# Attention with a Kronecker-built FFN on one core's 4096 rows: late x tiles turned by DMA, weight turns spread, last value projection and last values moved

**Profile.** One profiled execution on the slowest core, in us unless ns is written; L12 is line 12 of the kernel. 1 busy time (PEld: TensorE's weight loads), 2 busy tenths in 40 slices (PEclk: granted clock), 3 DMA queues, 4 the chain that ended last, 5 costly groups with the idle time before them and its releaser, 6 DMA issues.

```text
span 1319.6 us, 16878 instructions; the slowest of 8 cores (1316.0 to 1319.6 us)
## 1 busy us (share of the span) xinstructions
PE 1283.7 (97%) x6259; PEld 601.8 (46%) x6382; DVE 538.3 (41%) x871; ACT 342.5 (26%) x475; POOL 168.9 (13%) x119
## 2 busy tenths in 40 slices
PE   5999999899999999999999999999999999999998
PEld 3455554344444444444444444444444444444443
DVE  2454585334333333333343324432444144414441
ACT  2445244221321122212222222222122211232111
POOL 2231024111111111111111101110111011101110
PEclk8999999999999999999999999999999999999999
DMA  9693034032213221332023302231222222322222
GB/s 132 143 216 119 1 113 113 1 64 64 65 52 77 64 64 35 82 76 65 33 66 83 76 33 65 67 82 44 64 64 67 61 65 64 64 65 65 64 64 64
DMA packets 153440, 94.47 MB, mean 72 GB/s; under 512 B 135416, under 2 KB 137488, under 8 KB 153360
## 3 DMA queue, kind: packets, MB, share of 16 engines
q1 hardware_dynamic: 148016, 85.00, 25.6%
q0 software_dynamic: 5344, 8.39, 4.4%
HBM read 51.43 MB, written 16.78 MB: 52 GB/s over the span
## 4 chain that ended last, share of the span: by engine, by line
PE 96%; DMA 2%; issue 1%; DVE 1%; ACT 0%; POOL 0%; DVEq 0%; POOLq 0%; ACTq 0%; SPq 0%
PE ring L766 33%; PE po L808 32%; PE ring L653 8%; PE po L636 4%; PE pf L636 4%; PE pf L793 2%; PE pf L779 2%; PE pf L786 2%; PE ring L608 2%; PE po L688 1%; PE pf L743 1%; DMA V<-W 1%; PE pf L688 1%; PE po L833 1%; PE po L743 1%
## 5 line engine op out<-in xcount | busy, mean ns | idle before, releaser
L766 PE MATMUL ring<-XT,GT 128*128 128x512 bf16 x2008 | 447.8, 381 | 6.7 <-ACT Et L593 4.4
L808 PE MATMUL po<-V,ET 128*128 128x512 bf16 x1942 | 435.5, 379 | 2.2
L766 PEld LDWEIGHTS ring<-XT,GT 128*128 128x128 bf16 x2048 | 201.0, 98 | 248.4 <-issue 8.7
L808 PEld LDWEIGHTS po<-V,ET 128*128 128x128 bf16 x1984 | 194.1, 98 | 234.1
L454 DVE TENSOR_REDUCE mx<-ring 128x1 f32<-128x512 f32 x256 | 176.7, 690 | 219.8 <-PE ring L766 219.5
L480 DVE SCALAR_TENSOR_TENSOR xr<-po,rrv,xr 128x1024 f32<-128x1024 f32 x31 | 39.8, 1284 | 420.4 <-PE po L808 420.4
L297 POOL TENSOR_TENSOR xr<-xr,cb 128x1024 f32<-128x1024 f32 x32 | 75.1, 2346 | 950.7 <-DVE junk L459 950.7
L588 ACT ACTIVATE S<-ring 128x512 f32<-128x512 f32 x128 | 76.4, 597 | 427.4 <-DVE mx L454 427.4
L593 ACT ACTIVATE Et<-ring,ngm 128x2048 bf16<-128x2048 f32 x32 | 63.0, 1967 | 301.3 <-DVE ngm L473 301.3
L653 PE MATMUL ring<-XT,A 128*128 128x512 bf16 x504 | 111.4, 379 | 0.4
L653 PEld LDWEIGHTS ring<-XT,A 128*128 128x128 bf16 x512 | 50.1, 98 | 60.4
(11 more groups left out here) (105 smaller groups left out, 702.9 us busy)
## 6 DMA issues: line engine op xcount, KB each, us to landing
xr<-x SPq DMA_DIRECT2D x42, 512.0 KB, 3.5
out<-xr SPq DMA_DIRECT2D x31, 512.0 KB, 2.6
S<-x SPq DMA_DIRECT2D x22, 512.0 KB, 4.4
V<-W POOLq DMA_DIRECT2D x8, 512.0 KB, 21.2
V<-W POOLq DMA_DIRECT2D x2, 1024.0 KB, 17.9
A<-W POOLq DMA_DIRECT2D x4, 512.0 KB, 8.6
ET<-Et SPq DMA_TRANSPOSE x64, 4.6
xr<-b SPq DMA_DIRECT2D x1, 512.0 KB, 6.1
```

The costliest lines, as they stand in the source:

```text
L766: mm = e.matmul(bank[tb % 4], GT[:, c, rows(i % 4)], XT[:, c, tb * 512:(tb + 1) * 512], start=(c == 0), stop=(c == 7))
L808: mm = e.matmul(po[:, v * 512:(v + 1) * 512], ET[:, i % 2, tj, :], V[:, tj, v * 512:(v + 1) * 512], start=(tj == 16), stop=(tj == 15))
```

**Timings so far.**

| | before |
|---|---|
| time, median of 3 runs (lowest to highest) | 1320.55 us (1319.98 to 1320.62) |
| the profiled execution's own time | 1321.16 us |
| its span (slowest core; all cores) | 1319.6 us (1316.0 to 1319.6) |
| TensorE busy | 1283.7 us (97%) |
| VectorE, ScalarE, GpSimd busy | 538.3, 342.5, 168.9 us |
| TensorE on the chain that ended last | 96% |
| mean granted clock of the slowest core | 0.994 |

**Reference program.**

```python
xn = _layernorm(x, axis=-1)            # x: (8, 4096, 1024)
# attention, one head of width 1024
Q = xn @ W1 + b1;  K = xn @ W2 + b2;  V = xn @ W3 + b3
attn = softmax(einsum('bse,bte->bst', Q, K) / sqrt(1024))
a = (attn @ V) @ W4 + b4
# complex linear layer; W_real, W_imag are 512x512, unfolded from G1 and G2
f_real = x_real @ W_real.T - x_imag @ W_imag.T + bias_real
f_imag = x_real @ W_imag.T + x_imag @ W_real.T + bias_imag
out = x + a + concat(f_real, f_imag)   # here x_real, x_imag are the halves of xn
```

**Modification.**

1. The turns of x tiles 18 to 31 move from TensorE to DMA transposes, issued by SyncE after each normalisation; x loads get a fourth buffer.
2. The eight W2 groups and eight W1 groups are turned in steps 4 to 15 of the value projections (W2 one a step, W1 two a step) instead of in a block behind step 15; the whole turned W1 gets a place in V, in place of a ring of two. Each group of weights waits for its own pair's load.
3. The matmuls for ub are 16 with 512 columns in place of 64 with 128, behind the second row block of A.
4. The value projection of tile 31 runs behind the scores of tile 0, ahead of its FFN matmuls; its eviction stands behind the exponentials of tile 0.
5. The first half of the last tile's values goes to pf, not po, and waits for its FFN sum instead of the combination of tile 30; only the second half waits for that.
6. In the opening, the statistics of x tile 0 stand ahead of the eviction of W3 group 6, and the scale computations of tiles 0 to 3 stand one place earlier in ScalarE's list.

```diff
+NPE = AFOLD + 2
...
-    xg = [S[:, 0:1024], S[:, 1024:2048], xr[:, 0, :]]
+    xg = [S[:, 0:1024], S[:, 1024:2048], xr[:, 0, :], Et[:, 2048:4096].bitcast(F32)]
...
+    W1T = V[:, 24:32, :]
...
+    last = [pf[:, 0:512], po[:, 512:1024]]
...
+    def step_groups(k):
+        w2 = [("w2", k - 4)] if 4 <= k < 12 else []
+        w1 = [("w1", 2 * k - 24), ("w1", 2 * k - 23)] if 12 <= k < 16 else []
+        return ([("xn", k + 2)] if k + 2 < NPE else []) + w2 + w1
+
+    groups = ([("w3", m) for m in range(8)] + [("xn", 0), ("xn", 1)]
+              + [g for k in range(AFOLD) for g in step_groups(k)])
+    seq = {g: q for q, g in enumerate(groups)}
+
+    def turned(k):
+
+        if k < NPE:
+            q = seq["xn", k]
+            return s_pt[q % 2], q // 2 + 1
+        return d_xt[k % 2], 16 * ((k - NPE) // 2 + 1)
...
-        for k in range(3):
+        for k in range(4):
             e.dma_start(xg[k], x_d[rows(k), :]).then_inc(d_xg[k], 16)
-        for k in range(3, NT):
-            e.wait_ge(s_lnap, k - 2)
-            e.dma_start(xg[k % 3], x_d[rows(k), :]).then_inc(d_xg[k % 3], 16)
-
+        for k in range(NT):
+            e.wait_ge(s_lnap, k + 1)
+            if k >= NPE:
+                e.dma_start_transpose(XT[:, :, rows(k)], xnn[k % 2]).then_inc(d_xt[k % 2], 16)
+            if k + 4 < NT:
+                e.dma_start(xg[k % 4], x_d[rows(k + 4), :]).then_inc(d_xg[k % 4], 16)
...
         def ln_apply(k):
             e.wait_ge(s_nmr, k + 1)
-            if k >= 2:
+            if k >= NPE + 2:
+                e.wait_ge(d_xt[k % 2], 16 * ((k - NPE) // 2))
+            elif k >= 2:
                 e.wait_ge(s_xtp, k - 1)
-            e.tensor_scalar(xnn[k % 2], xg[k % 3], rstd[:, k:k + 1], nmr[:, k:k + 1],
+            e.tensor_scalar(xnn[k % 2], xg[k % 4], rstd[:, k:k + 1], nmr[:, k:k + 1],
                             ALU.mult, ALU.add).then_inc(s_lnap, 1)
...
-        def evict_xn(k):
-            e.wait_ge(s_xtp, k + 1)
-            e.tensor_copy(XT[:, :, rows(k)], pt[0]).then_inc(s_pt[0], 1)
+        def evict_group(g):
+            kind, n = g
+            if seq[g] % 2:
+                return
+            e.wait_ge({"w3": s_w3tp, "xn": s_xtp, "w2": s_w2tp, "w1": s_w1tp}[kind], n + 1)
+            dst = {"w3": W3T, "xn": XT, "w2": W2T, "w1": W1T}[kind]
+            e.tensor_copy(dst[:, :, rows(n)], pt[0]).then_inc(s_pt[0], 1)
 
         def step(k):
             if k + 3 < NT:
                 shift(k + 3)
-            if k + 2 < NT and k % 2 == 0:
-                evict_xn(k + 2)
+            if k < AFOLD:
+                for g in step_groups(k):
+                    evict_group(g)
             if k + 4 < NT:
                 stats(k + 4)
...
-        evict_w3(4)
-        evict_w3(6)
+        evict_group(("w3", 4))
         stats(0)
+        evict_group(("w3", 6))
         stats(1)
         shift(0)
         stats(2)
         shift(1)
-        evict_xn(0)
+        evict_group(("xn", 0))
...
-        for m in (0, 2, 4, 6):
-            e.wait_ge(s_w2tp, m + 1)
-            e.tensor_copy(W2T[:, :, rows(m)], pt[0]).then_inc(s_pt[0], 1)
-        e.wait_ge(s_w1tp, 1)
-        e.tensor_copy(wring[0], pt[0]).then_inc(s_pt[0], 1)
         e.wait_ge(s_cm, 1)
-        e.tensor_copy(cc[:, :], bank[3][:, 0:9]).then_inc(s_c, 1)
-        weight_ops(7, 13)
-        for m in (2, 4, 6):
-            e.wait_ge(s_w1tp, m + 1)
-            e.wait_ge(s_am, m - 1)
-            e.tensor_copy(wring[0], pt[0]).then_inc(s_pt[0], 1)
-            if m < 6:
-                weight_ops(13 + 2 * (m - 2), 17 + 2 * (m - 2))
-        e.wait_ge(s_ubm, 8)
-        e.tensor_copy(ub[:, :], ring[:, 1024:2048]).then_inc(s_ub, 1)
-        e.wait_ge(s_ub, 1)
+        e.tensor_copy(cc[:, :], bank[2][:, 0:9]).then_inc(s_c, 1)
+        weight_ops(7, 12)
+        for h in range(2):
+            e.wait_ge(s_ubm, 2)
+            e.tensor_copy(ub[:, 512 * h:512 * (h + 1)], bank[2 + h]).then_inc(s_ub, 1)
+        weight_ops(12, 21)
+        e.wait_ge(s_ub, 2)
...
-        evict_w3(7)
+        evict_group(("w3", 7))
+        ln_rstd(0)
         evict_w34(12, 14)
-        ln_rstd(0)
+        ln_rstd(1)
         evict_w34(14, 16)
-        ln_rstd(1)
+        ln_rstd(2)
         evict_w34(16, 18)
-        ln_rstd(2)
         ln_rstd(3)
-        evict_xn(1)
+        evict_group(("xn", 1))
...
+            if i == 0:
+                evict_v(NT - 1)
...
+        def turn(g):
+            kind, n = g
+            q = seq[g]
+            if kind == "xn":
+                e.wait_ge(s_lnap, n + 1)
+                src, done = xnn[n % 2], s_xtp
+            else:
+                d_w, raw, done = {"w3": (d_w3[n // 2], W3raw, s_w3tp),
+                                  "w2": (d_w2[n // 2], W2raw, s_w2tp),
+                                  "w1": (d_w1[n // 2], W1raw, s_w1tp)}[kind]
+                e.wait_ge(d_w, 16)
+                src = raw[:, n, :]
             if q >= 2:
                 e.wait_ge(s_pt[q % 2], q // 2)
             for j in range(8):
-                tp = e.transpose(pt[q % 2][:, j, :], src(j), ident[:, :])
+                tp = e.transpose(pt[q % 2][:, j, :], src[:, rows(j)], ident[:, :])
             tp.then_inc(done, 1)
 
-        def w3_tps(m):
-            e.wait_ge(d_w3[m // 2], 16)
-            group(m, lambda j: W3raw[:, m, rows(j)], s_w3tp, m)
-
-        def xn_tps(k):
-            e.wait_ge(s_lnap, k + 1)
-            group(sq_xn(k), lambda j: xnn[k % 2][:, rows(j)], s_xtp, k)
-
-        def w2_tps(m):
-            group(sq_w2(m), lambda j: W2raw[:, m, rows(j)], s_w2tp, m)
-
-        def w1_tps(m):
-            group(sq_w1(m), lambda j: W1raw[:, m, rows(j)], s_w1tp, m)
-
-        def v_tile(k):
-            q = sq_xn(k)
-            e.wait_ge(s_pt[q % 2], q // 2 + 1)
-            if k == 0:
-                e.wait_ge(s_w34e, 18)
-            elif k in (AFOLD, AFOLD + 1):
-                e.wait_ge(s_ae, k - AFOLD + 7)
-            else:
-                e.wait_ge(s_vev, k - 1)
-            for h in range(2):
-                for j in range(8):
-                    mm = e.matmul(big[(k + 1) % 2][:, h * 512:(h + 1) * 512],
-                                  XT[:, j, rows(k)], W34[:, j, h * 512:(h + 1) * 512],
-                                  start=(j == 0), stop=(j == 7))
-            mm.then_inc(s_vmm, 1)
+        def v_half(k, h):
+            if h == 0:
+                e.wait_ge(*turned(k))
+                if k == 0:
+                    e.wait_ge(s_w34e, 18)
+                elif k in (AFOLD, AFOLD + 1):
+                    e.wait_ge(s_ae, k - AFOLD + 7)
+                else:
+                    e.wait_ge(s_vev, k - 1)
+            for j in range(8):
+                mm = e.matmul(big[(k + 1) % 2][:, h * 512:(h + 1) * 512],
+                              XT[:, j, rows(k)], W34[:, j, h * 512:(h + 1) * 512],
+                              start=(j == 0), stop=(j == 7))
+            if h == 1:
+                mm.then_inc(s_vmm, 1)
...
         for k in range(AFOLD):
-            xn_tps(k + 2)
-            v_tile(k)
-
-
-        e.wait_ge(d_w2, 64)
-        for m in range(8):
-            w2_tps(m)
-        e.wait_ge(d_w1, 64)
-        w1_tps(0)
-        w1_tps(1)
+            gs = step_groups(k)
+            for g in gs[:2]:
+                turn(g)
+            v_half(k, 0)
+            for g in gs[2:]:
+                turn(g)
+            v_half(k, 1)
+
+
+        for b in range(2):
+            e.wait_ge(s_pt[b], (len(groups) - 1 - b) // 2 + 1)
         for m in range(8):
             for j in range(8):
-                e.matmul(bank[3][:, m:m + 1], W2T[:, j, rows(m)], b1c[:, j:j + 1],
+                e.matmul(bank[2][:, m:m + 1], W2T[:, j, rows(m)], b1c[:, j:j + 1],
                          start=(j == 0), stop=(j == 7))
         for j in range(8):
-            mm = e.matmul(bank[3][:, 8:9], b2rep[:, j, :], b1c[:, j:j + 1],
+            mm = e.matmul(bank[2][:, 8:9], b2rep[:, j, :], b1c[:, j:j + 1],
                           start=(j == 0), stop=(j == 7))
         mm.then_inc(s_cm, 1)
         for m in range(8):
-            q = sq_w1(m)
-            e.wait_ge(s_pt[q % 2], q // 2 + 1)
-            if m == 4:
-                e.wait_ge(s_c, 1)
-            for j in range(8):
-                mm = e.matmul(ring[:, 1024 + m * 128:1024 + (m + 1) * 128],
-                              b2rep[:, j, :], wring[m % 2][:, j, :],
-                              start=(j == 0), stop=(j == 7))
-            mm.then_inc(s_ubm, 1)
             if m < 2:
                 e.wait_ge(s_vev, AFOLD - 1 + m)
             else:
@@ -741,18 +736,23 @@
             for h in range(2):
                 for j in range(8):
                     mm = e.matmul(big[(m + 1) % 2][:, h * 512:(h + 1) * 512],
-                                  wring[m % 2][:, j, :], W2T[:, j, h * 512:(h + 1) * 512],
+                                  W1T[:, j, rows(m)], W2T[:, j, h * 512:(h + 1) * 512],
                                   start=(j == 0), stop=(j == 7))
```

(157 more changed lines are left out.)

**After the run.** Faster: a run takes 1.2% less time than it did.

| | before | after |
|---|---|---|
| time, median of the runs | 1320.59 us | 1305.9 us (1303.73 to 1306.03) |
| ratio to before, 95% interval | | 0.9883 [0.9864, 0.9903] |
| the profiled execution's own time | 1321.16 us | 1303.73 us |
| span of the slowest core, all cores | 1319.6 us (1316.0 to 1319.6) | 1302.2 us (1299.9 to 1302.2) |
| span of the median core | 1317.35 us | 1301.15 us |

The kernel is 1.2% faster. The median core gained 16.2 us.

What follows compares the result with a forecast made beforehand. TensorE was taken to bound the kernel almost throughout. Terms 6.3 + 2.3 + 3.45 + 3 + 1.8 = 16.9 us, with perhaps 1 to 3 us more, gave about 1302 us, range 1296 to 1311 us.

Steps and rivals of the forecast that it cites:

- The turns given to DMA: Value projections: 14 of 32 x-tile turns leave TensorE for DMA, 0.45 us each, saving 6.3 us.
- The rival on the DMA path: Transposes and x loads in one queue run serially, adding about 45 us over 14 tiles, giving about 1345 us; slower: chance 0.07.
- The gap ahead of tile 1: Tile 1's scores waiting 4.4 us: projection 31 moved there saves 3.45 us, about 3 us of clock returns.
- The forecast's 3.4 us: Gap before tile 1's scores: full-speed time lost to clock at 0.69 and 0.74 over 12 us.
- The weight turns spread: 16 weight turns spread among projections should no longer wait for an eviction, saving 2.3 us.
- The last values: At the end, the first half of the last values no longer waits for tile 30's combination, saving 1.8 us.
- The opening: Normalisation ahead of the last W3 eviction, and a shorter clock dip around the weight fold, may bring 1 to 3 us.

**Why the prediction was right: the terms of its sum held, the opening brought nothing.**

The main cause of the 16.2 us that the median core gained (14.7 us in the median time, 1320.59 to 1305.9 us) is TensorE work and waits taken off a chain that is TensorE nearly throughout. Two parts make up three quarters of it: projection 31 moved into the gap ahead of tile 1's scores, 6.6 us, and the turns of 14 x tiles given to DMA, 5.8 us.

**The turns given to DMA, forecast 6.3 us.** In the stage of projections 16 to 29 TensorE gained 5.8 us for 13 turns, 0.446 us each, and 0.45 us more for the one ahead of projection 16; 0.5 us was lost again in the first group of G, the projection by A of tiles 0 to 3. With these turns alone put back on TensorE the median span was 5.2 us longer, 6.0 us counted from the first projection. The Trainium skill, TensorE: Matmul & The Clock Gate, section Back-to-back issue gap, gives N / 2.4 + 2.5 ns for the isolated step between matmuls of N columns; an estimate by that rule is 0.447 us for eight turns of 128 columns, and the trace agrees. The same section gives 81 ns for matmuls of 128 columns in a sustained stream and 131 ns for those of 512; here a turn took 55.8 ns in such a stream, and 16 matmuls of 512 columns took 3.45 us in projection after projection, 216 ns each, and the measurement decides.

**The rival on the DMA path, forecast as 45 us at worst.** It did not come. That rival had each transpose and each x load run one after the other, 8.1 us per tile. On core 7 the new transposes landed 3.6 us after issue (3.0 to 5.7), within the 6.9 us that two buffers leave, and loads lay alongside them: in the stretch from 170 to 215 us the DMA share was 0.92 (0.46 before). The Trainium skill, Advanced Engine Details and Errata, section X-Bar Transpose (TRN2), says that such transposes are as fast as ordinary transfers. Here one of 256 KB took 3.6 us to land, as a 512 KB load in the loop did (3.5 us), and the x loads of 512 KB into S, part of them in the same stretch, took 5.4 us; that does not contradict it, and no run here measures the rate.

**What it did cost, which the forecast left out.** The loads of the FFN's two biases stand in SyncE's list behind the last x tiles. By the median of eight cores the later of them landed at 215.8 us, against 213.1 us before, while TensorE reached G at 212.2 us in place of 221.5. On core 7 VectorE sat idle for 12.7 us until they came; the sums that use them were late, so was the first eviction of G, and TensorE waited 0.8 to 1.2 us on four of eight cores. With the turns back on TensorE this wait vanished.

**The gap ahead of tile 1, forecast 3.45 us for the projection off the path and 3 us for the clock.** The start of tile 0 came 3.46 us earlier, the stretch to tile 1's scores shrank by 0.8 us although it holds the projection now, and their first half took 6.90 in place of 9.24 us: 6.6 us in all. The forecast left about 1 us of the wait; 0.2 us stayed, since VectorE's last step ahead of the exponential took 0.22 us in place of about 1.0 us, GpSimd's sum no longer lying beside it. The last part is the clock. The rows of before show it at 0.69 and 0.74 over 12 us around the 4.4 us wait, between its two levels of 1.2 and 2.4 GHz, and after the change it was 1.00 there on every core. With the projection done in both places the kernel took 1306.21 us, and with it in the old place alone 1308.96 us, though that has 16 matmuls fewer. The forecast's 3.4 us was too much even for its own core, where the half took 9.70 us, 2.8 us more than at full clock: the clock had been low from 262.3 us, but TensorE started again only at 263.4 us, and a low clock while it waits costs nothing. The median core had 2.3 us. That the pair of terms came out at 6.6 us for 6.45 us is in part luck: 0.8 us more of the wait went than forecast, and 0.7 us less of the clock came.

**The weight turns spread, forecast 2.3 us.** The stages from the first projection to projection 16 gained 2.3 us in all, and about 2.9 us where the clock is full before and after: on cores without the dip in the opening the stage of projections 0 to 15 took 70.4 and then 71.0 us with six W1 groups more in it, 2.7 us of turning that left the stage of A. Of the gain in A's stage 0.45 us is an x turn, so about 2.5 us belong to the weights. The waits of 2.3 and 0.7 us for the evictions went and two of 0.8 us, which the forecast did not have, came; the rest was idle time in smaller pieces (about 0.9 us, an estimate from the stage times less their matmuls), so the size came out near the forecast in part by luck. With the block put back the kernel took 3.2 us more from the first projection on, of which 1.1 us is a wait of that variant alone.

**The last values, forecast 1.8 us.** The wait of 1.8 us is gone from the list of waits and the stage up to the last values is 1.9 us shorter. This part was not undone alone.

**The opening, forecast 1 to 3 us with the clock around the weight fold: the step that failed.** The forecast said that tiles would be normalised earlier, the scales of tiles 0 to 3 being computed earlier on ScalarE. On core 7 tile 2's scale now came at 53.1 us, 3.1 us ahead of VectorE's eviction of x tile 0 (in the kernel before it came 0.3 us behind it), but in VectorE's list the shift of tile 2 still stood behind that eviction, which waits for its turn at 56.3 us; the normalisation of tile 2 started at 57.3 us, 1.1 us behind the start of the eviction as before. TensorE's wait stayed at 2.2 us on every core. With the shift put ahead of that eviction the wait was 1.2 us, the clock kept 1.00 there on all eight cores in place of two, and the kernel took 1301.17 us. The gain was there to be had; the change had removed only one of two holds. The dip of the clock in the opening even came on six cores after the change and on four before, about 0.6 us of the median core. The forecast did not say which dip it meant: the one near 132 us, behind the block of weight turns, was on three cores before (1.4 us each) and on none after. That is a gain, but one of the spread turns.

The forecast of 1302 us was of the slowest core, and its sum of 16.9 us compares with 16.1 us measured by stages, or 17.0 us from the first projection to the end. The rest, to 1305.9 us, is the opening that brought nothing and the slowest core: in two of the three runs one core stood at 1304.4 and 1304.5 us while the median core was at 1300.8 and 1301.3 us. What held that core is open, since those runs have no trace.

**What to carry to other kernels.**

Where one engine is the whole chain, read the time of a change off that engine's own cadence and waits; that gave each term here within 0.8 us. Count a lower clock only while the engine runs, not while it waits. A gap on TensorE can cost its length and then the clock behind it, so independent matmuls that must be done anyway are well placed there. When a result is made ready earlier on one engine, follow it through the next engine's list in program order: an unrelated wait ahead of its consumer can keep back the whole gain, and a transfer that nobody waited for, queued behind the sped-up stage, may become the next wait.

**What the runs showed of the hardware.**

- The clock does not fall at every gap, and the length of the gap alone did not decide it. Behind the 2.2 us gap of the opening it fell on six of eight cores in the changed kernel and on four in the one before; behind 1.2 us on none. Over all the kernels run with the 2.2 us gap it fell on 32 of 48 cores. Behind the 4.4 us gap it fell on all 16 cores of two kernels. It also fell behind no long gap at all: where TensorE met four waits for ScalarE of at most 0.8 us and two for VectorE of at most 0.5 us among the weight turns, it fell on three of the four cores before that had kept it in the opening. Where it fell in the opening, TensorE lost 1.6 to 1.7 us (72.0 against 70.4 us, and 72.7 against 71.0 us, for the same stage).
- What a lower clock cost at tile 1's scores was half of the time that TensorE ran under it, within 0.05 us on all 16 cores, and that time differed behind the same 4.4 us wait: the first half of tile 1's scores took 8.2 to 9.7 us over the cores of the kernel before, and 8.2 to 9.8 us with projection 31 put back, against 6.9 us at full clock.
- VectorE's step of one column per partition ahead of tile 0's exponential took 0.99 us beside a sum of 1.14 us on GpSimd, and 0.22 us without it. Two additions of 128x1024 on VectorE took 4.20 and 4.89 us in the kernel before and 1.23 us each in the changed one, where they ran after GpSimd's two weight sums instead of in the same stretch. That the engines held each other up is seen in the ends: in all 21 cases in the traces in which such an addition started inside one of these sums (all 16 before, four with the x turns back on TensorE, one with the weight block back), it ended 1.08 us after the sum did, whether that made it 1.48 or 4.90 us long; clear of them it took 1.23 us. GpSimd's second sum took 4.85 us beside the addition and 4.06 us without it.
